# Value products of an attention stage in two blocks of six slots, with projections evicted ahead of the next exponential

### What is the reference?

```python
qh = (q @ Wq + bq).reshape(B, LQ, HEADS, D_K).transpose(0, 2, 1, 3)
kh = (k @ Wk + bk).reshape(B, LKV, HEADS, D_K).transpose(0, 2, 1, 3)
vh = (v @ Wv + bv).reshape(B, LKV, HEADS, D_K).transpose(0, 2, 1, 3)
scores = jnp.einsum('bhqd,bhkd->bhqk', qh, kh) * scale
attn = jax.nn.softmax(scores, axis=-1)
out = jnp.einsum('bhqk,bhkd->bhqd', attn, vh)
return concat @ Wo + bo
```

### Which lines change?

The value products of slots 0 to 5 are issued in slot 7 and those of slots 6 to 11 in slot 1 of the next batch; there are eight exponential buffers in place of six; ACT evicts the projection of the slot before ahead of the slot's exponential, where it did so last in the slot; and PE counts up a semaphore 48 times at the start of the stage. The branch bodies for the eviction are moved without an edit.

```diff
+LEAD = 48
...
-    RING = 6
+    RING = 8
+    BLOCK = SLOTS // 2
...
             pe.wait_ge(s["w_here"], NW)
+            for _ in range(LEAD):
+                apart(pe, m)
...
                         if slot == 1 and there(b - 1, B):
-                            for c in range(CHUNKS):
-                                weigh(b - 1, k if j else nk, 1 - j, SLOTS - CHUNKS + c)
-                        elif slot % CHUNKS == 1 and slot > 1 and there(b, B):
-                            for c in range(CHUNKS):
-                                weigh(b, k, j, slot - 1 - CHUNKS + c)
+                            for n in range(BLOCK):
+                                weigh(b - 1, k if j else nk, 1 - j, BLOCK + n)
+                        if slot == 1 + BLOCK and there(b, B):
+                            for n in range(BLOCK):
+                                weigh(b, k, j, n)
...
                     for slot in range(SLOTS):
+                        if slot - 1 in work:
+                            kind, q, i = work[slot - 1]
+                            act.wait_ge(s[kind + "_ps"], q * COUNT[kind] + i + 1)
...
                         if there(b, B):
                             n = b * SLOTS + slot
                             act.wait_ge(s["st_ps"], n + 1)
...
-                        if slot - 1 in work:
-                            kind, q, i = work[slot - 1]
-                            act.wait_ge(s[kind + "_ps"], q * COUNT[kind] + i + 1)
```

More of the change, by code:

```diff
@@ L1137, in step @@
                     for slot in range(SLOTS):
+                        if slot - 1 in work:
+                            kind, q, i = work[slot - 1]
+                            act.wait_ge(s[kind + "_ps"], q * COUNT[kind] + i + 1)
+                            if kind == "k":
+                                after(act, s["k_rest"], (q - 1) * KE + i + 1)
+                                act.activation(kf[:, i, :], pj[:, 0:SC], ACT.Identity, bias=bk[:, i:i + 1]).then_inc(s["k_sb"], 1)
+                            elif kind == "q":
+                                after(act, s["q_rest"], q)
+                                act.activation(qf[:, :, i, :], misc[:, 0:GT].rearrange("p (b s) -> p b s", b=2), ACT.Identity, bias=bqs[:, i:i + 1], scale=DK ** -0.5).then_inc(s["q_sb"], 1)
+                            else:
+                                after(act, s["pv_ps"], (q - 3) * SLOTS)
+                                act.activation(dims_of(V[nk if j == 0 else k][:, 1 - j, i, :]), pj[:, 0:E].rearrange("p (h d) -> p h d", h=NH), ACT.Identity, scale=vmask[:, i:i + 1]).then_inc(s["v_sb"], 1)
                         if there(b, B):
```

### What did one profiled run look like?

One profiled execution on the slowest core, in us unless ns is written; L12 is line 12 of the kernel. 1 busy time (PEld: TensorE's weight loads), 2 busy tenths in 40 slices (PEclk: granted clock), 3 DMA queues, 4 the chain that ended last, 5 costly groups with the idle time before them and its releaser, 6 DMA issues. The chain is left out here.

```text
span 1046.0 us, 28029 instructions
## 1 busy us (share of the span) xinstructions
PE 898.1 (86%) x9208; PEld 746.1 (71%) x9208; DVE 818.5 (78%) x1622; ACT 578.9 (55%) x1188; POOL 595.7 (57%) x665
## 2 busy tenths in 40 slices
PE   3488888887955499999999999999974999999996
PEld 2378777777854377777777777777652788888885
DVE  3569888888854878888888888888855888888885
ACT  0547575656623167878887888877761232233322
POOL 4666876677566756666666666666201644443332
PEclk9799999999988689999999999999995999999998
DMA  4101010100014477777777777777502000000001
GB/s 136 35 10 37 18 35 18 35 18 26 9 53 105 123 187 187 189 195 188 188 193 188 190 193 187 188 190 189 140 3 100 5 4 24 22 22 22 22 18 35
DMA packets 84276, 97.50 MB, mean 93 GB/s; under 512 B 33090, under 2 KB 77316, under 8 KB 81028
## 3 DMA queue, kind: packets, MB, share of 16 engines
q1 hardware_dynamic: 84212, 96.69, 35.6%
HBM read 68.63 MB, written 27.87 MB: 92 GB/s over the span
## 5 line engine op out<-in xcount | busy, mean ns | idle before, releaser
L1108 DVE TENSOR_REDUCE nm<-bank 112x1 bf16<-112x375 f32 (+1 forms) x352 | 244.6, 720 | 47.1 <-PE bank L1008 46.8
L1142 ACT ACTIVATE PT<-bank 128x448 f32<-128x448 f32 x384 | 204.9, 545 | 63.2 <-PE bank L1021 56.8
L1008 PE MATMUL bank<-KS,QS 126*112 126x375 bf16 x512 | 145.9, 337 | 6.5 <-DVE nm L1108 3.2
L1021 PE MATMUL bank<-QS,KS 127*128 127x112 bf16 x1536 | 140.6, 214 | 2.9 <-ACT PT L1142 2.3
L1538 POOL TENSOR_TENSOR hT<-h,hT 128x448 fp32r<-128x448 f32 x64 | 79.2, 1272 | 103.6 <-DVE hT L124 103.6
L1021 PEld LDWEIGHTS bank<-QS,KS 127*128 127x128 bf16 x1536 | 96.6, 98 | 38.1 <-ACT PT L1142 10.8
L131 PEld LDWEIGHTS bank<-w,hT 128*112 128x112 f32 x768 | 92.2, 175 | 12.6 <-issue 6.0
L131 PE MATMUL bank<-w,hT 128*112 128x256 f32 x768 | 97.1, 282 | 3.4 <-POOL hT L1538 3.1
L986 PE MATMUL bank<-PT,V 128*17 128x112 f32 (+1 forms) x3072 | 99.6, 262 | 0.1
L124 POOL CAST kp<-kf 128x375 bf16<-128x375 f32 x64 | 31.8, 497 | 115.8 <-ACT kf L1177 65.1
L1503 ACT ACTIVATE h<-bank,b 128x448 f32<-128x448 f32 x64 | 40.6, 635 | 99.2 <-PE bank L1373 98.4
(11 more groups left out here) (181 smaller groups left out, 2005.1 us busy)
## 6 DMA issues: line engine op xcount, KB each, us to landing
k_parts<-kp SPq DMA_DIRECT2D x32, 562.5 KB, 4.8
KS<-k_parts SPq DMA_DIRECT2D x32, 562.5 KB, 5.2
KS<-k_parts SPq DMA_DIRECT2D x32, 375.0 KB, 5.9
ctxr<-in_ctxT SPq DMA_DIRECT2D x32, 187.5 KB, 2.8
KS<-k_parts SPq DMA_DIRECT2D x32, 187.5 KB, 6.0
q_parts<-qp SPq DMA_DIRECT2D x16, 336.0 KB, 3.5
QS<-q_parts SPq DMA_DIRECT2D x32, 168.0 KB, 5.7
xT<-in_xT SPq DMA_DIRECT2D x16, 224.0 KB, 2.8
```

The source lines that it names most:

```text
L1008: mm = pe.matmul(mx_bank[bank_of(g, h - first)][0:S, 0:SC], QS[kk][jj][0:SHIFT_ROW, h, :], KS[kk][jj][0:SHIFT_ROW, h, :], start=True, stop ...
L1021: mm = pe.matmul(st_bank[slot % 2][:, i * S:(i + 1) * S], KS[k][j][:, u * 4 + i, CHUNK[c]:CHUNK[c] + 128], QS[k][j][:, u * 4 + i, :], star ...
L1108: dve.tensor_reduce(nm[:, first:first + n], src, AX.X, ALU.max, negate=True).then_inc(s["max_done"], 1)
L1142: act.activation(PT[(j * SLOTS + slot) % RING][:, :], st_bank[slot % 2][:, 0:W], ACT.Exp).then_inc(s["pt_done"], 1)
```

### How fast was the old version?

| | |
|---|---|
| median of 3 runs | 1046.99 us (1045.18 to 1047.76) |
| the profiled execution's own time | 1048.07 us |
| its span | 1046.0 us |
| PE busy | 898.1 us (86%) |
| DVE busy | 818.5 us (78%) |
| ACT busy | 578.9 us (55%) |
| POOL busy | 595.7 us (57%) |

### Faster or slower?

The edit cost 2.3% of the run time.

| | before | after |
|---|---|---|
| median | 1047.38 us (1045.18 to 1049.93, 4 runs) | 1071.48 us (1070.1 to 1073.12, 4 runs) |
| ratio, 95% interval | | 1.023 (1.0209 to 1.0251) |
| profiled span | 1046.0 us | 1069.2 us |

What follows compares the result with a forecast made beforehand. The prediction took DVE's order of maxima, not busy PE, to bound the attention stage. 31 batches times 0.5 us gave +16 us, 1063 us (1075 with all of the second half); range 1035 to 1079 us, slower 0.65.

Steps and rivals of the forecast that it cites:

- the value block between two row-score products: Slot 1: block grows from three slots to six, 0.52 us of weight loads DVE waits for; +0.5 us per batch, +16 us.
- The blocks of slots 4 and 10, which go, hide behind DVE: Attention stage, slots 4 and 10: the two value blocks removed per batch were already hidden behind DVE's work.
- The rival: Attention stage: PE is the bound, 62 removed blocks each return some 0.35 us; -22 us, 1025 us; faster given 0.25.
- the longer block in slot 7 costs "about zero": Slot 7: block grows as much as slot 1's, but PE arrives earlier by what slot 4 saved; about zero.
- ScalarE's new order: Slot 5: evicting V (0.47 us) first delays rz and DVE's aN; up to +0.4 us, little of it counted.
- The 48 increments: Start of the stage: semaphore increments cost at most a few us, once.

### Why was the prediction right in its direction, and which of its steps missed?

The forecast was slower, 1063 us; the kernel took 1071.48 us where it had taken 1047.38. The parts of the change, put in one after the other, add up to this: ScalarE's order alone took 1048.8 us; the whole change with the value products of slots 6 to 8 weighed in slot 10 again, so that only the block in slot 7 is long, 1057.61; the whole change 1071.48. That is 1.4 us for the order, 8.8 for the long block in slot 7 and 13.9 for the long block in slot 1. The increments and the eight buffers came in with the second step, and the block of slot 4 left with it, so the 8.8 us hold those too.

**The main cause, and it was forecast: the value block between two row-score products.** DVE's chain of maxima sets the pace of the cross-attention, though PE's busy share there was 100% before, and a value block of six slots now stands in slot 1 between the row-score products of groups 5 and 6. DVE idled 0.88 us per batch there where it had idled 0.26. With slots 6 to 8 weighed in slot 10 again and all else as in the changed kernel, that idle time fell to 0.36 us and the kernel to 1057.61 us: 13.9 of the 24.1 us. The step priced it at 0.5 us per batch and 16 us; the period, 12.9 us per batch before, gave back 0.40 us. Its size was about right.

**"The blocks of slots 4 and 10, which go, hide behind DVE": nothing speaks against it.** No run took them out alone, but what they freed showed up as PE waiting for DVE's maxima, 0.28 and 0.27 us at the products of groups 4 and 10. The rival, PE as the bound and some 22 us to be won from the gaps around 62 removed blocks, was wrong: with one block per batch put back the kernel was faster by 13.9 us, not slower.

**The step that failed: the longer block in slot 7 costs "about zero".** PE was to arrive early by what slot 4 saved. It does not arrive early enough: in the changed kernel the transpose of the maxima started 0.3 us after the last reduction (553.96 to 554.25) where it had started 0.1 us after it (561.06 to 561.15), and DVE idled 1.03 and 1.15 us by turns for the next group where it had idled 0.83 and 0.96. That is 0.2 us per batch, some 6 us over 31 batches. By the times it is 8.8 us: with the block of slot 1 short again and that of slot 7 still long, the kernel was 10.2 us slower than before, and ScalarE's order alone accounts for 1.4 us of that by its own run. The forecast ended 8.5 us short, about the size of this term, which it put at nothing. What the step overlooked is that PE can't keep the time that slot 4 saves: it waits for the maximum of group 8 before the product of group 10, by the very order on which the rest of the forecast stood. Under the old order of ScalarE it waits for evictions besides: with the two long blocks, the increments and ScalarE's old order, the value projections waited 0.74 and 0.43 us, DVE idled 1.89 us, and the kernel took 1081.1 us.

**ScalarE's new order: right as to the wait, wrong as to the account.** It was priced as a cost of 0 to 0.4 us per batch by way of rz and aN. That wait is there, 0.26 us. Alone, the order moved the kernel from 1047.43 to 1048.8 us, within its interval of no change, though the period of its steady part grew by 0.26 us; the two do not agree, and why stays open. But with the long blocks it is a gain of 9.6 us (1081.1 to 1071.48): it hands PE its projection bank back sooner, so the longest of those waits falls from 0.74 to 0.26 us. A part that is worth nothing alone can repay part of another's cost.

**The 48 increments: "at most a few us, once" was true and missed the point.** Alone they took 1047.93 against 1047.43 us, nothing that can be told. But taken out of the changed kernel they leave it at 1118.09 us, 46.6 us more: TensorE stops four times, 38.6 us in sum by its own waits, with nothing to wait for that the profile shows, and 36 more instruction packets (0.59 MB) are fetched. The forecast assumed, without seeing it, that TensorE keeps running at the turn of its loop; that it came near in spite of this is luck, since it gave the increments no such part.

**The range.** Its lower end, 1035 us, stands on no sum of the forecast, and the 1025 us of its rival lies outside it.

The Trainium skill, "Runtime: NRT & Kernel Launch", section "Instruction fetch mechanics", says that instructions are fetched in blocks of 16 KiB and that a taken branch whose target lies outside the window held forces a fetch before execution goes on. The trace agrees as far as it shows: 0.59 MB in 36 packets is 16.4 KB each, and with the long blocks and without the increments the stops lie one pass of the loop apart (69 us under ScalarE's old order). The loop's code is the same with the increments and without, so its length alone does not decide. That the increments work by shifting where the loop's code lies against these blocks was argued, not shown: other numbers than 48 were not run.

### What carries over to other kernels?

Look for the engine whose idle gaps are few, always in the same slots and always ended by the same producer: what is put right in front of that producer is paid for almost in full (here 0.56 us of weight loads, 0.40 us per batch), and what is taken away where the producer then waits anyway can't be expected to pay, however full its busy share. Fewer and longer blocks of one kind of work on an in-order engine hold up whatever stands behind them, so place them where the waiting engine has work queued. And time each part of a change both alone and taken out of the whole: here two parts that did nothing that could be told alone were worth 9.6 and 46.6 us in the presence of the long blocks.

### What was not expected of the hardware?

TensorE stopped for about 11 us at a time (8.3 and 8.6 us in two of the eight cases), four times, at each turn of its loop, in two kernels: those with the long value blocks and without the 48 trivial instructions ahead of the loop. The count of instruction packets on their queue, 72 in place of 36, is the sign to look for. Each stop also left PE slow for a while: in one of the two kernels the granted clock was 0.50, the lower of its two levels (1.2 GHz), over 4.6 us behind a stop of 11 us and 1.00 after that, a block of 48 value products took 2.44 us right behind the stop and 1.35 us eight us later, and the mean granted clock over 400 to 700 us was 0.91 and 0.92 where the kernel before and after had 1.00. The slow stretches cost less than the stops. Within the cross-attention, from its first exponential to ScalarE's table load, the changed kernel without the increments took 44.0 us more than with them (496.2 against 452.2), of which the stops are 38.6 us; the kernel with the long blocks and ScalarE's old order took 50.2 us more without them (508.4 against 458.2), of which the stops are 44.2. Some 6 us are left, 1.5 us per stop, which fits the slow stretches but was not tested by itself.
